# First stage of a transformer block: row scales in two halves, loads of x interleaved, context loaded in two pieces

## The diff under test

The scales are made in two parts: tiles 0 to 15, and 16 to 35. VectorE does the statistics of the first 16 tiles, their variances and scales, and then takes the bias of pairs 0 to 4 in turn with the remaining statistics; the second part's scales come behind bias 4. ScalarE has the roots of the first part behind the keys' second root and those of the second part behind the fourth, ahead of its first Silu. SyncE loads rows and columns of x in turn, and the context in two pieces, its first 512 columns ahead of everything else of x. GpSimd's wait on `small` goes from 7 to 14, which is when both parts of the scales are there. TensorE projects pair 0 and pairs 1 and 2 earlier, convolves seven pairs behind instead of five, and turns the own tiles at pair 11 instead of 8. The block that wrote six constants ahead of everything is gone; VectorE writes them in the first stage.

```diff
@@ -128,7 +129,7 @@
     def project(self, pe, n, out):
         w = CHW[n % 4]
-        pe.wait_ge(self.g.ctx_in[n // 4], 16)
+        pe.wait_ge(self.g.ctx_first if n == 0 else self.g.ctx_in[n // 4], 16)
         return self.nc.tensor.matmul(out[:, 0:w], self.g.wkh[:, :], self.g.ctxT[n // 4][:, self.cols(n)], start=True, stop=True)\
             .then_inc(self.k_mm, 1)
@@ -218,9 +219,10 @@
         sem = lambda n: g.sem("t_" + n)
         NT = VT + OT
         QUANT = {8: (0,), 9: (1, 2), 10: (3,), 12: (5,)}
-        GROUP, VSB, LAGV, VBANKS, ROOTS = 8, 4, 5, 4, 2
-        EARLY = {2: (0, 1)}
+        GROUP, VSB, LAGV, VBANKS = 8, 4, 7, 4
+        EARLY, FIRST = {1: (0,), 2: (1, 2)}, 2 * 8
         NG = VT // GROUP
+        PARTS = (slice(0, FIRST), slice(FIRST, NT))
         NB, NV = VT // 2, VT // 4
         xnat, xcols = sb("xnat", [P, NT, E]), sb("xcols", [P, VT, P])
         toepc, coef = sb("toepc", [ROWS, B * P]), sb("coef", [ROWS, CONV_HEADS])
@@ -258,16 +260,22 @@
                     tiles = slice(GROUP * n, GROUP * n + GROUP)
                     sp.dma_start(xnat[:, tiles, :], a["x_rows"][:, tiles, :]).then_inc(nat_in[n], 16)
+                sp.dma_start(g.ctxT[0][:, 0:KCH], a["ctx_cols"][0][:, 0:KCH]).then_inc(g.ctx_first, 16)
                 rows_of_x(0)
-                sp.dma_start(g.ctxT[0][:, :], a["ctx_cols"][0]).then_inc(g.ctx_in[0], 16)
-                for n in range(1, NG):
-                    rows_of_x(n)
-                sp.dma_start(xnat[:, VT:NT, :], a["x_own"].rearrange("(t p) e -> p t e", p=P)).then_inc(own_in, 16)
-                for n in range(NG):
+                sp.dma_start(g.ctxT[0][:, KCH:S], a["ctx_cols"][0][:, KCH:S]).then_inc(g.ctx_in[0], 16)
+                def cols_of_x(n):
                     tiles = slice(GROUP * n, GROUP * n + GROUP)
                     sp.dma_start(xcols[:, tiles, :], a["x_cols"][:, tiles, :]).then_inc(cols_in[n], 16)
-                    if n == 2:
-                        sp.dma_start(cm[:, C_REST:NCM, :], mats[:, C_REST:NCM, :]).then_inc(cmr_in, 16)
+
+                rows_of_x(1)
+                cols_of_x(0)
+                rows_of_x(2)
+                cols_of_x(1)
+                rows_of_x(3)
+                sp.dma_start(xnat[:, VT:NT, :], a["x_own"].rearrange("(t p) e -> p t e", p=P)).then_inc(own_in, 16)
+                cols_of_x(2)
+                sp.dma_start(cm[:, C_REST:NCM, :], mats[:, C_REST:NCM, :]).then_inc(cmr_in, 16)
+                cols_of_x(3)
                 sp.dma_start(wt[:, WU:BW, :], a["weights"][:, WU:BW, :]).then_inc(uo_in, 16)
                 weights.load(sp)
                 sp.dma_start(wt[:, BW:NW, :], a["weights"][:, BW:NW, :]).then_inc(rest_in, 16)
@@ -284,7 +292,7 @@
                 weights.pad(pool)
                 pool.wait_ge(weights.padded, 2)
                 nc.gpsimd.memset(queries.natural[:, :, :, :], 0.0).then_inc(queries.zeroed, 1)
-                pool.wait_ge(small, 7)
+                pool.wait_ge(small, 14)
                 for n in range(4):
                     keys.split(pool, n)
                 for n in range(QSTEPS):
@@ -349,14 +357,12 @@
                         keys.project(pe, n + 1, pk[:, 0, :])
                     need(pe, keys.krs_ln, n)
                     keys.variance(pe, n, pk[:, 1, :])
-                    if n == 2:
-                        warm(3)
+                    if n == 1:
+
+                        pe.wait_ge(prod_in, 4)
+                        nc.tensor.matmul(pc[:, 1, 0:P], cm[:, C_CENTER, :], wq[:, :], start=True, stop=True).then_inc(prod, 1)
                     for m in EARLY.get(n, ()):
                         project(m)
-                    if n == 1:
-
-                        pe.wait_ge(prod_in, 4)
-                        nc.tensor.matmul(pc[:, 1, 0:P], cm[:, C_CENTER, :], wq[:, :], start=True, stop=True).then_inc(prod, 1)
                 def turn():
                     pe.wait_ge(normed, 2 * OT)
                     pe.wait_ge(v_biased, VBANKS)
@@ -367,8 +373,7 @@
                     ins.then_inc(xn_tr, 1)
                 def gates():
-                    pe.wait_ge(xn_in, 1)
-                    pe.wait_ge(base_in, 1)
+                    pe.wait_ge(turned_in, 2)
                     pe.wait_ge(uo_in, 16)
                     for u in range(2):
                         ins = nc.tensor.matmul(pu[:, u, :], wt[:, WU + u, :], xnT[:, :], start=True, stop=True)
@@ -382,13 +387,14 @@
                     ins.then_inc(out_mm, 1)
                 for m in range(NB):
-                    if m > 1:
+                    if m > 2:
                         project(m)
-                    if m == 8:
+                    if m == 11:
                         turn()
                     if m >= LAGV and (m - LAGV) % 2 == 0:
                         convolve((m - LAGV) // 2)
                 gates()
+                convolve(NV - 3)
                 pe.wait_ge(v_biased, NB - 3)
                 keys.values(pe, 0, pk[:, 0, :])
                 convolve(NV - 2)
@@ -406,6 +412,16 @@
                 act.dma_start(g.bias[:, :], a["columns"]).then_inc(small_in, 16)
                 act.dma_start(bvb[:, :], a["bv_rows"]).then_inc(small_in, 16)
                 act.preload_act_table_set(LN_EXP)
+
+                def roots_of(part):
+                    tiles = PARTS[part]
+                    act.wait_ge(small, 7 * part + 3)
+                    nc.scalar.activation(ln1[:, tiles], var[:, tiles], ACT.Ln, bias=g.eps[:, 0:1]).then_inc(roots, 1)
+                    nc.scalar.activation(ln2[:, tiles], var[:, tiles], ACT.Ln, bias=g.eps[:, 1:2]).then_inc(roots, 1)
+                    act.wait_ge(roots, 4 * part + 2)
+                    nc.scalar.activation(rstd[:, tiles], ln1[:, tiles], ACT.Exp, scale=-0.5).then_inc(roots, 1)
+                    nc.scalar.activation(sd[:, tiles], ln2[:, tiles], ACT.Exp, scale=0.5).then_inc(roots, 1)
+
                 act.wait_ge(prod, 1)
                 nc.scalar.copy(g.wkh[:, :], pu[:, 0, P:2 * P]).then_inc(prod_in, 1)
                 nc.scalar.copy(wvc[:, :], pu[:, 1, 0:D1]).then_inc(prod_in, 1)
@@ -418,16 +434,13 @@
                     if n < 3:
                         keys.square(act, n + 1, pk[:, 0, :])
                     keys.root(act, n, pk[:, 1, :])
-                    if n == ROOTS:
-                        act.wait_ge(small, 3)
-                        nc.scalar.activation(ln1[:, :], var[:, :], ACT.Ln, bias=g.eps[:, 0:1]).then_inc(roots, 1)
-                        nc.scalar.activation(ln2[:, :], var[:, :], ACT.Ln, bias=g.eps[:, 1:2]).then_inc(roots, 1)
-                        act.wait_ge(roots, 2)
-                        nc.scalar.activation(rstd[:, :], ln1[:, :], ACT.Exp, scale=-0.5).then_inc(roots, 1)
-                        nc.scalar.activation(sd[:, :], ln2[:, :], ACT.Exp, scale=0.5).then_inc(roots, 1)
+                    if n == 1:
+                        act.wait_ge(warmed, 1 + len(EPSILONS))
+                        roots_of(0)
                     if n == 1:
                         act.wait_ge(prod, 3)
                         nc.scalar.copy(g.wqc[:, :], pc[:, 1, 0:P]).then_inc(prod_in, 1)
+                roots_of(1)
                 act.wait_ge(zeroed, 1)
                 act.wait_ge(small_in, SMALL)
@@ -460,24 +473,55 @@
             def _(dve):
                 v = nc.vector
                 v.memset(g.identb[:, :], 1.0).then_inc(warmed, 1)
...
+                for n, value in enumerate(EPSILONS):
+                    v.memset(g.eps[:, n:n + 1], value).then_inc(warmed, 1)
+
+                def statistics(tiles):
+                    for k in tiles:
+                        if k % GROUP == 0:
+                            dve.wait_ge(nat_in[k // GROUP] if k < VT else own_in, 16)
+                        ins = v.bn_stats(out=st[:, k, :], in_=xnat[:, k, :])
+                    ins.then_inc(stats, 1)
+
+                def variances(part):
+                    tiles = PARTS[part]
+                    dve.wait_ge(stats, (2, 5)[part])
+                    col = lambda n: st[:, tiles, n:n + 1].rearrange("p k o -> p (k o)")
+                    v.tensor_tensor(tmp[:, 0, tiles], col(1), col(4), ALU.subtract)
+                    v.tensor_tensor(tmp[:, 1, tiles], col(2), col(5), ALU.add)
+                    v.tensor_tensor(mu[:, tiles], col(1), col(4), ALU.add).then_inc(small, 1)
+                    dve.wait_ge(small, 7 * part + 1)
+                    v.scalar_tensor_tensor(out=var[:, tiles], in0=tmp[:, 0, tiles], scalar=0.25, in1=tmp[:, 0, tiles], op0=ALU.mult,
+                                           op1=ALU.mult)
+                    v.tensor_scalar(mu[:, tiles], mu[:, tiles], 0.5, None, ALU.mult).then_inc(small, 1)
+                    dve.wait_ge(small, 7 * part + 2)
+                    v.scalar_tensor_tensor(out=var[:, tiles], in0=tmp[:, 1, tiles], scalar=1.0 / E, in1=var[:, tiles], op0=ALU.mult,
+                                           op1=ALU.add).then_inc(small, 1)
+
+                def scales(part):
```

(75 more changed lines are left out.)

## What the kernel has to compute

```python
def reference(x, ctx_1024, ...):                  # x: 16 x 256 x 128, context: 16 x 1601 x 128
    x = x + L0_attn(_layernorm(x))                # this change: the stage that computes it
    x = x + L0_xattn(_layernorm(x), ctx_1024)     # its keys are begun in the same stage
    x = x + L0_ffn(_layernorm(x)); x = x + L1_attn(...); x = x + L1_xattn(...); x = x + L1_ffn(...)
    return x

def L0_attn(x):                                   # n, b, e = x.shape
    xn = x / (norm(x) * d ** -0.5 + 1e-8)
    u, v = silu(xn @ Wu.T + bu), silu(xn @ Wv.T + bv)
    o = toeplitz_causal(v, zero, pos)             # along n, 8 heads of 32 columns
    return (u * o) @ Wo.T + bo + x
```

## Where the time went without the edit

| | us |
|---|---|
| median of 3 runs | 327.44 |
| profiled execution, its own time | 325.02 |
| its span (slowest core, core 6) | 323.4 |
| span of core 0 | 320.8 |
| VectorE waits for the last root (`tsd`) | 3.1, until 27.76 |
| first stage of core 6: first bias of a pair starts | 29.27 |
| last convolution ends | 52.76 |
| next stage's first instruction on every engine | 56.66 to 57.15 |
| busy in the span | PE 87%, DVE 68%, ACT 66%, GpSimd 26% |

### Profiler output for the unedited kernel

The page is one execution under the profiler, slowest core; times in us unless marked ns, Lnnn a source line. Parts: engine busy times, 40 slices in busy tenths (PEclk is TensorE's granted clock), DMA queues, the critical chain, the costliest instruction groups (busy, mean ns, idle before and its releaser), DMA issues. The chain is left out here.

```text
span 323.4 us, 9058 instructions; the slowest of 8 cores (318.8 to 323.4 us)
## 1 busy us (share of the span) xinstructions
PE 282.8 (87%) x3009; PEld 136.0 (42%) x3009; DVE 219.1 (68%) x449; ACT 213.5 (66%) x363; POOL 85.7 (26%) x157
## 2 busy tenths in 40 slices
PE   7488998799799999899899899989998788988884
PEld 3136776446333333333343233324535345544343
DVE  0285983669998798788668996898224989237322
ACT  1067835664568968887786878977884464653744
POOL 5003967158701030010122261234000114014100
PEclk9989999999999999999999999999999999999999
DMA  6997331242322221000000000000000000000001
GB/s 134 289 309 251 107 96 58 104 154 105 137 77 106 108 104 61 1 2 2 2 0 3 4 0 2 2 3 3 0 2 2 1 2 1 2 0 4 2 1 34
DMA packets 6813, 18.40 MB, mean 57 GB/s; under 512 B 928, under 2 KB 3056, under 8 KB 6768
## 3 DMA queue, kind: packets, MB, share of 16 engines
q1 hardware_dynamic: 6272, 17.65, 16.4%
q10 hardware_dynamic: 496, 0.16, 0.3%
HBM read 15.91 MB, written 1.90 MB: 55 GB/s over the span
## 5 line engine op out<-in xcount | busy, mean ns | idle before, releaser
L1239 DVE TENSOR_REDUCE mpart<-slot 128x2 f32<-128x802 f32 x128 | 122.0, 989 | 18.6 <-PE slot L1004 16.8
L1188 ACT ACTIVATE pT<-slot 128x1024 f32<-128x1024 f32 (+1 forms) x78 | 78.0, 1022 | 14.8 <-PE slot L1016 14.2
L1004 PE MATMUL slot<-Kst,Qu 64*128 64x401 f16 x256 | 43.6, 336 | 7.7 <-ACT pT L1188 4.0
L1033 PE MATMUL acc<-pT,v 128*9 128x256 f32 (+1 forms) x624 | 47.9, 381 | 0.0
L1016 PE MATMUL slot<-Qs,Kst 64*128 64x256 bf16 (+1 forms) x416 | 40.9, 273 | 2.5 <-DVE mpart L1239 1.4
L1004 PEld LDWEIGHTS slot<-Kst,Qu 64*128 64x128 bf16 x256 | 14.0, 93 | 38.5 <-issue 36.4
L1188 ACT ACTIVATE kU<-slot 128x1024 f32<-128x1024 f32 (+1 forms) x26 | 26.6, 1023 | 3.2 <-PE slot L1016 3.0
L1016 PEld LDWEIGHTS slot<-Qs,Kst 64*128 64x128 f16 (+1 forms) x416 | 14.6, 95 | 29.4 <-issue 26.6
L1914 DVE TENSOR_REDUCE c_nmax<-lring 128x2 f32<-128x256 f32 (+1 forms) x32 | 15.8, 546 | 5.4 <-PE lring L1589 5.4
L168 POOL TENSOR_TENSOR kn<-kU,krs 128x512 f32<-128x512 f32 (+1 forms) x8 | 8.3, 1039 | 35.8 <-DVE tscale L496 23.1
L1794 ACT ACTIVATE Kst<-lring 128x256 f32<-128x256 f32 (+1 forms) x32 | 13.8, 488 | 5.6 <-PE lring L1589 5.6
(11 more groups left out here) (382 smaller groups left out, 497.5 us busy)
## 6 DMA issues: line engine op xcount, KB each, us to landing
Kst<-kscr SPq DMA_DIRECT2D x32, 200.1 KB
xnat<-in_x_rows_dram SPq DMA_DIRECT2D x4, 512.0 KB, 13.1
xcols<-in_x_cols_dram SPq DMA_DIRECT2D x4, 512.0 KB, 15.8
ctxT<-in_ctx_cols_dram SPq DMA_DIRECT2D x2, 800.5 KB, 8.0
kscr<-khl SPq DMA_DIRECT2D x4, 400.2 KB
wt<-in_weights_dram SPq DMA_DIRECT2D x1, 576.0 KB, 9.4
cm<-in_const_mats_dram SPq DMA_DIRECT2D x1, 512.0 KB, 15.2
wp<-in_wp_dram SPq DMA_DIRECT2D x2, 256.0 KB, 5.4
```

Source lines behind the costliest of these rows:

```text
L1004: ins = mm(slot("PAIR", n)[:, o, 0:UCOL], Qu[b][64 * o:64 * o + 64, 2 * q + i, P * half:P * half + P], keys.Kst[b][64 * o:64 * o + 64, 2 * ...
L1033: ins = mm(acc[32 * i:32 * i + HD + 1, 0:L], keys.v9[b][0:r, kt, 4 * q + i, :], pT[s % PBUF][0:r, i % 2, L * (i // 2):L * (i // 2) + L], s ...
L1188: activation(pT[s % PBUF][0:r, :, :], slot("SCORES", s)[0:r, :, :], ACT.Exp).then_inc(exp_done, 1)
L1239: v.tensor_reduce(mpart[gr % 2][:, half, 2 * i:2 * i + 2, c], slot("PAIR", n)[:, :, 0:UCOL], AX.X, ALU.max)\
```

## On the chip

Change in run time: +1.9%.

The changed kernel takes 332.05 us (median of 4 runs, 330.96 to 332.82) against 327.28 us (326.61 to 328.96); the ratio is 1.0189, 95% interval 1.0146 to 1.0232. It is slower, by 1.5 to 2.3% by the interval; the quotient of the two medians alone is 1.0146. Runs in a slower state, which sets in now and then with either kernel, are left out of all medians, ratios and means here. The profiled execution went from 325.02 to 331.94 us, and the span of its slowest core from 323.4 to 330.3.

A forecast was written before the change was run, and what follows sets the result against it. The prediction took the first block to be bounded by GpSimd's split, then SyncE's store and eight loads, with under 1 us of slack. GpSimd begins 5 us later: 327.4 + 4.4 = 331.8 us, 80% range 328.6 to 334.4.

The forecast's parts named there:

- Two chains end the block, and the loads' chain has under 1 us of slack: First block's end: VectorE's chain, and GpSimd's split with SyncE's store and eight loads, out at about 55.7, next stage 56.66.
- The second half of the scales at 34.4 us: VectorE, first block: summed work ahead of the second scales ends at 34.4 us, so GpSimd begins 5 us later.
- VectorE's wait of 3.1 us for the roots: VectorE, first block: the change fills this 3.1 us wait; the sum still counts a wait of about 2 us.
- The first bias: VectorE, first block: the change brings the first bias forward, to about 23 us.
- The convolutions later, not earlier: TensorE, first block: last convolution comes later, as the first Silu waits for the second roots, 35 instead of 31.
- Nothing behind takes the slip up: Behind the first block: a slip stays; core 0, 2.7 us ahead of core 6 at the loads, ends 2.6 us ahead.
- the sum, 4.4 us: Whole kernel: the 4.4 us added to 327.4 us for the late split, store and loads.
- the total of 331.8 us: Whole kernel: predicted time 331.8 us; chance of slower by over 1% 0.66.
- The other side: First block: no VectorE wait for roots, second scales at 32, end follows VectorE; 327.0 us, no chance of its own.

## Looking back

### Why the prediction was right in direction and total, and what its sum left out

**The main cause.** The change makes GpSimd wait for the scales of all 36 row tiles, which it now gets 5.5 us later (34.79 instead of 29.29 us), and behind its split stand the store of the keys and eight loads that SyncE must issue before the block ends. The next stage starts 5.6 us later (mean of the cores). The kernel before with this one wait made longer, and nothing else changed, takes 332.68 us, ratio 1.019; the whole change has 1.0189. A second chain is late too: VectorE's last addition comes 2.6 us later (mean of the cores), but it still ends ahead of the loads.

**Two chains end the block, and the loads' chain has under 1 us of slack: right.** With the split 5.5 us later the first copied load goes out at 56.38 instead of 50.40, and the next stage begins at 62.56 instead of 56.66, while VectorE was done at 58.20. With the eight loads moved out of the block VectorE ended it, and the next stage began 3.2 us earlier (mean of the cores). The kernel didn't get that back: it took 330.88 us, as the first score product then waited for the loads.

**The second half of the scales at 34.4 us, by a sum over VectorE's work: right, measured 34.35 to 34.53.** Its parts fit less well than their sum. The change was said to fill VectorE's wait of 3.1 us for the roots, and the sum held it at 2 us; it was 3.2 us, and the rest a little less. VectorE sits idle at another place, as the roots stand behind the keys' second root on ScalarE. The first bias started at 24.01 and not at about 23.

**The convolutions later, not earlier: right, but not priced.** The first Silu begins at 34.61 instead of 31.03, as ScalarE takes the second roots first. TensorE idles for 7.6 us and runs at a granted clock of 0.60 from 36 to 40 us (1.00 before), and its last convolution ends at 54.59 instead of 52.76. VectorE's last addition of the block comes 2.6 us later on the mean of the cores. With the eight loads moved out of the block in both kernels the change still costs 1.9 us of mean span in the profiled executions and 2.4 over all runs, though 0.6 us of the median only.

**Nothing behind takes the slip up: right, but more was lost there.** What was mis-sized is the sum, 4.4 us, made of a split 5 us later less the slack. The rows show a split 5.8 us later on the mean of the cores, 5.6 us at the block's end and 1.4 us more up to the next stage's first maximum, 6.8 us of mean span. The prediction held no term for TensorE's clock: idle for 4.9 us at the block's end, it was granted 0.83 from 60 to 70 us, where it had had 1.00. With 20 products on unused data there the clock was 1.00 and the 1.4 us were gone, but the products held the block's end 1.3 us longer, and the kernel took 332.19 us. The Trainium skill, "TensorE: Matmul & The Clock Gate", section "Part 1: The HAM clock gate (the "warmup" mystery)", says that the low clock is the default and activity lifts it. The trace agrees, with 0.83 behind the idle stretch and 1.00 behind the products. The median rose by 4.8 us only, so the total of 331.8 us fits 332.05 better than its terms deserve, which is luck; the interval of the ratio reaches from 4.8 to 7.6 us.

**The other side, VectorE not waiting for the roots and the block following VectorE: it didn't happen.** VectorE waited, and the block followed SyncE. An early split doesn't open this side either. With GpSimd waiting for the first half of the scales only, it works beside VectorE's small operations, which then take 1.30 us instead of 0.18. VectorE's last addition ends at 61.8 instead of 58.2, and the kernel takes 333.63 us. Left open is whether another order of the second half (its statistics ahead of the first bias) would keep both chains short; it wasn't tried. Nor were the new order of the loads, the later convolutions and the block of constants that is gone run by themselves, so what each gives or costs isn't shown.

### What to carry to other kernels

When a result is made in two parts, look for who waits for the last part: here the first bias came 5.3 us earlier, and GpSimd, which needed none of these scales as data, paid 5.5 us. In a stage that ends with a barrier, price the chain that ends last there, loads that are only issued included, and not the engine that the change speeds up. Idle time of TensorE at such a barrier can have a second price in the stage behind it (here 4.9 us of it cost 1.4 us more); add it to the slip.

### What the runs showed that was not expected

- A wait that guards none of the data of GpSimd's split kept two engines apart. With it shortened, VectorE's operations on two tensors of 20 elements a row went from 0.18 to 1.17 to 1.30 us beside GpSimd's, each as long as GpSimd's own (1.16 to 1.26).
- Eight loads moved from the end of one block to the head of the next, with the block's end unchanged, cost the kernel before 1.2% (ratio 1.0124 [1.0062, 1.0186]): the first score product then waited 1.7 us for them on core 6, and the clock behind it was 0.60 instead of 1.00 (66 to 72 us).
- Products on unused data kept the clock at 1.00, but 20 of them at 0.22 us outlasted the wait that they filled by 1.3 us on the mean of the cores, and gave nothing net.
